# Linear attention's weight transposes: v's chunks moved into the MLP before, the others into a PSUM bank of their own, copies shared out

**Profile.** How to read it: one execution, slowest core, us unless ns; L and a number is a source line. 1 busy time by engine, 2 the same in 40 slices (tenths; PEclk the granted TensorE clock), 3 DMA queues, 4 the chain that set the end, 5 groups by cost and what they waited for, 6 DMA issues and landing times.

```text
span 3849.0 us, 61686 instructions; the slowest of 8 cores (3815.9 to 3849.0 us)
## 1 busy us (share of the span) xinstructions
PE 3337.9 (87%) x19909; PEld 1625.3 (42%) x20256; DVE 1746.5 (45%) x3423; ACT 1275.7 (33%) x2474; POOL 991.6 (26%) x1071
## 2 busy tenths in 40 slices
PE   2888699997896999987788979959999889689999
PEld 1444344443453444433444434524444345334444
DVE  2788422213885322233355558853222278732222
ACT  2666211113663211113343346621111166421110
POOL 3333332212333331101000123333212133333120
PEclk8898799998997999987888989979999899889999
DMA  5000591850002956713100210029456100289392
GB/s 98 27 25 10 56 117 17 76 75 1 2 2 23 127 50 79 88 47 47 17 20 17 63 43 2 2 25 133 42 55 79 18 2 2 23 86 90 54 140 77
DMA packets 413563, 188.17 MB, mean 49 GB/s; under 512 B 379414, under 2 KB 379670, under 8 KB 413260
## 3 DMA queue, kind: packets, MB, share of 16 engines
q0 software_dynamic: 394272, 137.63, 35.1%
q1 hardware_dynamic: 18988, 46.59, 3.7%
HBM read 304.77 MB, written 16.79 MB: 84 GB/s over the span
## 4 chain that ended last, share of the span: by engine, by line
PE 76%; DVE 7%; issue 6%; ACT 4%; POOL 3%; DMA 3%; SPq 1%; DVEq 0%; ACTq 0%; POOLq 0%
PE PS L845 30%; PE PS L834 16%; PE PS L718 9%; PE PS L759 3%; PE PS L988 2%; PE PS L785 2%; PE PS L747 2%; PE PS L1014 2%; PE PS L770 2%; PE PS L1002 2%; POOL a_qpb L527 1%; DVE a_at L1174 1%; DMA c_Q<-c_Q 1%; DMA m_w1b<-fw 1%; PE PS L707 1%
## 5 line engine op out<-in xcount | busy, mean ns | idle before, releaser
L845 PE MATMUL PS<-m_ln,m_w1b 128*128 128x512 bf16 x5392 | 1204.1, 382 | 24.0 <-DVE m_ln L1293 7.8
L845 PEld LDWEIGHTS PS<-m_ln,m_w1b 128*128 128x128 bf16 x5504 | 540.6, 98 | 681.6 <-issue 44.2
L1215 DVE SCALAR_TENSOR_TENSOR m_h<-PS,c_b1a,m_gbf 128x512 bf16<-128x512 f32 (+1 forms) x352 | 264.1, 750 | 870.6 <-ACT m_gbf L1577 870.6
L834 PE MATMUL PS<-m_w2b,m_h 128*128 128x512 bf16 (+1 forms) x2756 | 615.7, 379 | 3.6 <-issue 0.6
L1577 ACT ACTIVATE m_gbf<-PS,c_b1g 128x512 bf16<-128x512 f32 (+1 forms) x352 | 241.8, 687 | 971.9 <-PE PS L845 971.8
L573 POOL DMA_DIRECT2D m_w1b<-fw x352 | 310.2, 889 | 964.0 <-PE PS L845 961.8
L1540 ACT ACTIVATE a_ex<-PS,a_mx 128x640 bf16<-128x640 f32 (+4 forms) x512 | 373.2, 730 | 222.8 <-DVE a_mx L1166 179.9
L718 PE MATMUL PS<-a_wqkv,a_xs 128*128 128x512 bf16 x1473 | 390.9, 400 | 33.6 <-issue 10.1
L834 PEld LDWEIGHTS PS<-m_w2b,m_h 128*128 128x128 bf16 (+1 forms) x2816 | 266.2, 98 | 347.7 <-issue 44.1
L1166 DVE TENSOR_REDUCE a_mx<-PS 128x1 f32<-128x640 f32 (+4 forms) x512 | 375.3, 734 | 45.8 <-PE PS L750 35.7
L1174 DVE TENSOR_TENSOR a_at<-PS,c_maskf 128x640 bf16<-128x640 bf16 (+4 forms) x512 | 228.9, 447 | 220.2 <-PE PS L759 215.8
(11 more groups left out here) (156 smaller groups left out, 3257.0 us busy)
## 6 DMA issues: line engine op xcount, KB each, us to landing
m_w1b<-fw POOLq DMA_DIRECT2D x336, 256.0 KB, 7.2
m_w2b<-fw POOLq DMA_DIRECT2D x84, 256.0 KB, 14.4
a_wqkv<-fw_qkv POOLq DMA_DIRECT2D x32, 384.0 KB, 13.7
n_xio<-x SPq DMA_DIRECT2D x16, 512.0 KB, 3.6
x_xr<-x SPq DMA_DIRECT2D x16, 512.0 KB, 4.7
x2spill<-c_X SPq DMA_DIRECT2D x16, 512.0 KB, 2.7
x_xr<-x2spill SPq DMA_DIRECT2D x16, 512.0 KB, 5.2
y<-c_X SPq DMA_DIRECT2D x16, 512.0 KB, 6.3
```

Source lines behind the costliest of these rows:

```text
L834: i = e.matmul(reg, self.h2[0:kj, j, tt * 128:(tt + 1) * 128], self.w2b[0:kj, j, oh * 512:(oh + 1) * 512], start=(j == 0), stop=(j == NH - 1))
L845: i = e.matmul(reg, w[:, fc, :], self.ln2[:, fc, off:off + 512], start=(fc == 0), stop=(fc == NF - 1))
L1215: e.scalar_tensor_tensor(self.h2[0:wj, j, th * 512:(th + 1) * 512], self.pa[r % 3][0:wj, :], self.b1a_pp[0:wj, l * NH + j:l * NH + j + 1], ...
```

**Old kernel.**

- time, median of 3 runs: 3848.93 us
- the profiled execution's own time: 3850.74 us
- its span (slowest core, core 2): 3849.0 us
- spans of the eight cores: 3815.9 to 3849.0 us
- busy: TensorE, VectorE, ScalarE, GpSimd: 87%, 45%, 33%, 26% of the span
- chain that ended last: TensorE 76%, VectorE 7%, issue 6%, ScalarE 4%

**Reference program.**

```python
qkv = x @ w_qkv.T + b_qkv                 # x = LN(x): 2048 x 1024, w_qkv: 3072 x 1024
q, k, v = to_heads(jnp.split(qkv, 3, axis=-1))      # 16 heads of 64
q_prime = elu(q) + 1.0
k_prime = elu(k) + 1.0
kv_cumsum = jnp.cumsum(einsum('bhtd,bhte->bhtde', k_prime, v), axis=2)
context = einsum('bhtd,bhtde->bhte', q_prime, kv_cumsum)
norm = einsum('bhtd,bhtd->bht', q_prime, jnp.cumsum(k_prime, axis=2))
out = context / (norm[..., None] + 1e-6)
return out @ w_out.T + b_out
```

**Patch.** The eight chunks of v come first in the order of loading. TensorE transposes one behind each of the last eight tiles of the MLP of cl = 1 (`pe_wv`), and ScalarE copies it out of bank 7. All other chunks are transposed into bank 6 (`PU`), with a pair of semaphores of their own (`l_puw`, `l_pu`), and no longer stand in the order of bank 7. In a step VectorE copies the second chunk, ScalarE the first and the third; before, ScalarE copied all three. The statistics of four token tiles instead of two are taken in the MLP's last tiles; those of later quarters are taken at the end of steps p = 1 to 4 instead of behind the mask of steps 2 to 5, and ScalarE's root of the variance is a function of its own. Before the first step, v's products are interleaved with the transposes of tokens and of the remaining four chunks. The bias of v is loaded ahead of that of q and k. (Left out below: the list of semaphore names, which gains `l_puw` and `l_pu`.)

```diff
--- before.py
+++ after.py
@@ -85,7 +85,9 @@
 LWB = 3
 LWP = 6
 
-LCH = ([("qk", 16 + i) for i in range(4)] + [("qk", 0), ("qk", 8)] + [("qk", 20 + i) for i in range(4)] + [("qk", 1), ("qk", 9)])
+
+LCH = [("qk", 16 + i) for i in range(8)] + [("qk", 0), ("qk", 8), ("qk", 1), ("qk", 9)]
+NV = 8
 for _p in range(NF):
     LCH += [("o", _p)] + ([("qk", _p + 2), ("qk", _p + 10)] if _p < 6 else [])
 
@@ -106,17 +108,14 @@
 
 def lin_pt_order():
 
-    uses = [("w", 0), ("w", 1), ("ln", 0), ("w", 2), ("w", 3), ("ln", 1), ("ln", 2), ("ln", 3)]
-    uses += [("w", c) for c in range(4, 12)]
+    uses = [("w", c) for c in range(NV)] + [("ln", n) for n in range(4)]
     for st in range(LSTEPS):
         q, p = st // NF, st % NF
         uses.append(("k", st))
         if st:
             uses.append(("o", st - 1))
-        uses += [("w", c) for c in lin_chunks(st)[0:2]]
         if q < 3 and 3 <= p < 7:
             uses.append(("ln", (q + 1) * QN + p - 3))
-        uses += [("w", c) for c in lin_chunks(st)[2:3]]
     uses.append(("o", LSTEPS - 1))
     return {u: n for n, u in enumerate(uses)}
 
@@ -319,7 +318,7 @@
         self.PS = es.enter_context(nc.psum_tensor("PS", [128, 4096], F32))
         self.bank = bank = [self.PS[:, 512 * i:512 * (i + 1)] for i in range(8)]
         self.tb = [b.bitcast(BF16) for b in bank]
-        self.PT = self.tb[7]
+        self.PT, self.PU = self.tb[7], self.tb[6]
 
         self.sreg = [self.PS[:, 0:640], self.PS[:, 1024:1664]]
         self.avr = [b[:, 320:385] for b in bank[4:6]]
@@ -557,7 +556,7 @@
         elif cl == 1:
 
             e.wait_ge(s["mm1"], (cl + 1) * 2 * NU)
-            self.pool_w(e, 0, LWP)
+            self.pool_w(e, 0, 12)
 
     def pool_w1(self, e, cl, nw, upto):
 
@@ -590,12 +589,12 @@
     def pool_lin(self, e):
         s = self.sems
         self.wait_stage(e, ST_LIN)
+        e.dma_start(out=self.vb[:], in_=self.ab_qkv[2048:3072].unsqueeze(0).broadcast_to([128, 1024])).then_inc(s["l_vb"], 16)
         with self.nc.allow_non_contiguous_dma("small"):
             e.dma_start(out=self.bqk[:], in_=self.ab_qkv[0:2048].rearrange("(c p) -> p c", p=128),
                         allow_slow_non_contiguous=True).then_inc(s["abr"], 16)
-        e.dma_start(out=self.vb[:], in_=self.ab_qkv[2048:3072].unsqueeze(0).broadcast_to([128, 1024])).then_inc(s["l_vb"], 16)
         e.dma_start(out=self.aorow[:], in_=self.ab_out.unsqueeze(0)).then_inc(s["aor"], 16)
-        nw = self.pool_w(e, LWP, 12 + LWB)
+        nw = self.pool_w(e, 12, 12 + LWB)
         for st in range(LSTEPS):
             p = st % NF
             nw = self.pool_w(e, nw, min(len(LCH), 12 + LWB + 3 * st))
@@ -618,10 +617,17 @@
             kind, i = LCH[nw]
             src = self.aw_out[i * 128:(i + 1) * 128, :] if kind == "o" else self.aw_qkv[i * 128:(i + 1) * 128, :]
             if w_before(nw) is not None:
-                e.wait_ge(s["l_ptw"], PT_ORD["w", w_before(nw)] + 1)
+                self.wait_wT(e, w_before(nw))
             e.dma_start(out=self.w_slot(nw), in_=src).then_inc(s[f"l_wst{w_place(nw)}"], 16)
             nw += 1
         return nw
+
+    def wait_wT(self, e, c):
+
+        if c < NV:
+            e.wait_ge(self.sems["l_ptw"], PT_ORD["w", c] + 1)
+        else:
+            e.wait_ge(self.sems["l_puw"], c - NV + 1)
 
 
     def pe(self, e):
@@ -834,6 +840,8 @@
                         i = e.matmul(reg, self.h2[0:kj, j, tt * 128:(tt + 1) * 128], self.w2b[0:kj, j, oh * 512:(oh + 1) * 512],
                                      start=(j == 0), stop=(j == NH - 1))
                 i.then_inc(s["mm2"], 1)
+                if g and cl == 1:
+                    self.pe_wv(e, tt)
                 if g == 0 and tt in LN_TILE:
                     b, k = LN_TILE[tt]
                     self.pe_lnpair(e, cl, b, k)
@@ -874,21 +882,17 @@
     def pe_lin(self, e):
         s = self.sems
         self.wait_stage(e, ST_LIN)
-        for c in (0, 1):
-            self.pe_w(e, c)
-        self.pe_lnT(e, 0)
-        for c in (2, 3):
-            self.pe_w(e, c)
-        for n in range(1, QN):
+        for n in range(2):
             self.pe_lnT(e, n)
-        for n in range(QN):
+            self.pe_w(e, NV + n)
+        for n in range(2, QN):
+            self.pe_lnT(e, n)
+            self.pe_v(e, n - 2)
+            self.pe_w(e, NV + n)
+        for n in range(2, QN):
             self.pe_v(e, n)
-        for c in (4, 5):
-            self.pe_w(e, c)
         self.pe_qk(e, 0, 0)
         self.pe_qk(e, 0, 1)
-        for c in range(6, 12):
-            self.pe_w(e, c)
         e.wait_ge(s["aor"], 16)
         for st in range(LSTEPS):
             q, p = st // NF, st % NF
@@ -950,13 +954,23 @@
         for n in range(NF):
             self.pe_out(e, LSTEPS - NF + n, self.lob[n % 2])
 
-    def pe_w(self, e, c):
+    def pe_wv(self, e, c):
         s = self.sems
         e.wait_ge(s[f"l_wst{w_place(c)}"], 16 * w_count(c))
-        e.wait_ge(s["l_pt"], PT_ORD["w", c])
+        if c:
+            e.wait_ge(s["l_pt"], PT_ORD["w", c])
         for fc in range(NF):
             i = e.transpose(self.PT[:, fc * 128:(fc + 1) * 128], self.w_slot(c)[:, fc * 128:(fc + 1) * 128], self.ident[:])
         i.then_inc(s["l_ptw"], 1)
+
+    def pe_w(self, e, c):
+        s = self.sems
+        e.wait_ge(s[f"l_wst{w_place(c)}"], 16 * w_count(c))
+        if c > NV:
+            e.wait_ge(s["l_pu"], c - NV)
+        for fc in range(NF):
+            i = e.transpose(self.PU[:, fc * 128:(fc + 1) * 128], self.w_slot(c)[:, fc * 128:(fc + 1) * 128], self.ident[:])
+        i.then_inc(s["l_puw"], 1)
 
     def pe_lnT(self, e, n):
         s = self.sems
@@ -979,7 +993,7 @@
         s = self.sems
         q, p = st // NF, st % NF
         if st < NF:
-            e.wait_ge(s["l_pt"], PT_ORD["w", LCH.index(("qk", NF * qi + p))] + 1)
+            e.wait_ge(s["l_pu"], LCH.index(("qk", NF * qi + p)) - NV + 1)
         e.wait_ge(s["l_pt"], PT_ORD["ln", q * QN + 3] + 1)
         if st:
             e.wait_ge(s["l_ae"], 2 * st - 1 + qi)
@@ -1008,6 +1022,9 @@
         s = self.sems
         q, i4, oh = n // 8, n // 2 % 4, n % 2
         e.wait_ge(s["l_pt"], PT_ORD["o", q * NF + NF - 1] + 1)
+        if n == 0:
+
+            e.wait_ge(s["l_pu"], len(LCH) - NV)
         if n:
             e.wait_ge(s["l_res"], n - (n > LSTEPS - NF))
         for fc in range(NF):
@@ -1229,7 +1246,7 @@
                     e.tensor_tensor(xo, reg, xo, ALU.add).then_inc(s["m_res"], 1)
                 if g and cl % 2:
                     self.dve_fin(e, cl, t)
-                if g and cl == 1 and tt < 2:
+                if g and cl == 1 and tt < 4:
                     self.dve_lstat(e, tt)
                 if g == 0 and tt == 0:
                     self.dve_nrm(e, cl, 2)
@@ -1297,25 +1314,21 @@
     def dve_lin(self, e):
         s = self.sems
         self.wait_stage(e, ST_LIN)
+        self.dve_lnT(e, 0)
         e.memset(self.Sst[:], 0.0).then_inc(s["l_init"], 1)
-        for i4 in range(QN):
+        for i4 in range(2):
             e.memset(self.v1l[:, i4, :].rearrange("p (h u) -> p h u", u=65)[:, :, 64:65], 1.0)
-        self.dve_w(e, 0)
-        self.dve_lnT(e, 0)
-        self.dve_lstat(e, 2)
-        self.dve_w(e, 2)
         self.dve_lnT(e, 1)
-        self.dve_lstat(e, 3)
-        self.dve_lnT(e, 2)
-        self.dve_lnT(e, 3)
+        for i4 in range(2, QN):
+            e.memset(self.v1l[:, i4, :].rearrange("p (h u) -> p h u", u=65)[:, :, 64:65], 1.0)
         e.wait_ge(s["l_vb"], 16)
-        for n in range(QN):
+        for n in range(2, QN):
+            self.dve_lnT(e, n)
+            self.dve_v(e, n - 2)
+        for n in range(2, QN):
             self.dve_v(e, n)
-        self.dve_w(e, 4)
         self.dve_qk(e, 0, 0)
         self.dve_qk(e, 0, 1)
-        for c in (6, 8, 10):
-            self.dve_w(e, c)
         for st in range(LSTEPS):
             q, p = st // NF, st % NF
             b = st % 2
@@ -1323,8 +1336,6 @@
             e.tensor_tensor(self.lat[:].rearrange("p (c u) -> p c u", u=128),
                             self.lat2all.rearrange("p (c u) -> p c u", u=128),
                             self.maskl[:].unsqueeze(1).broadcast_to([128, 8, 128]), ALU.mult).then_inc(s["l_atm"], 1)
-            if q < 3 and 2 <= p < 6:
-                self.dve_lstat(e, (q + 1) * QN + p - 2)
             if p % 2 == 0 and st >= NF + 2:
                 self.dve_ln2(e, (st - NF) // 2 - 1)
             if st + 1 < LSTEPS:
@@ -1342,10 +1353,14 @@
                 e.tensor_tensor(steps[k + 1], self.ldsb[:, k * 65:(k + 1) * 65], steps[k], ALU.add).then_inc(s["l_S"], 1)
             if st + 1 < LSTEPS:
                 self.dve_qk(e, st + 1, 1)
+            if len(lin_chunks(st)) > 1:
+                self.dve_w(e, lin_chunks(st)[1])
             if q < 3 and 3 <= p < 7:
                 self.dve_lnT(e, (q + 1) * QN + p - 3)
             if st + QN < 4 * NF:
                 self.dve_v(e, st + QN)
+            if q < 3 and 1 <= p < 5:
```

(54 more changed lines are left out.)

**Estimate beforehand.** The prediction took the stage to be bound by TensorE, kept waiting and then run at a lower clock. Its terms, 22 + 35 + 24 = 81 us, were cut to 72: 3777 us, range 3750 to 3815.

**After the run.** Run time went down by 2.9%.

The changed kernel takes 3739.1 us, against 3850.7 us for the kernel before in the same rounds: a ratio of 0.9714 (95% interval 0.9702 to 0.9726), 111.6 us less. That is outside the forecast range of 3750 to 3815 us, on the fast side. Two of the six executions of each kernel were 2.9 to 5.8% longer, those of the changed kernel with one die at a lower granted clock; without them the medians are 3736.9 and 3848.6 us, 111.8 apart, and what follows compares undisturbed executions alone, of which the first three experiments have one each, the profiled one.

A forecast was written before the change was run, and what follows sets the result against it.

The forecast's parts named there:

- 24 us for steps 8 to 31: Steps 8 to 31: statistics a step earlier give back some 12 us in each of two groups of five steps.
- the prediction's first sentence: In this stage TensorE does most work but is kept waiting, and after each wait runs at a lower granted clock.
- the term for steps 0 to 7: Steps 0 to 7: second bank removes the chunk's wait for the output's copy; 35 us saved, part of it clock.
- The discount from 81 to 72 us: Whole kernel: summed gain of 81 us lowered to 72 as likeliest, since removed waits often return behind another engine.
- the case that got 0.41: Whole kernel: faster by over 2%, chance 0.41.
- The entry: MLP's last matmul to first step's transposes: 54.7 us to about 28, 27 saved; MLP grows about 5; net 22.
- The fear that the time might end near 3840: Steps 0 to 7: VectorE's additional copy may delay each step as bank 7 did, leaving only the entry's gain.
- the prediction's own terms: Gains of 22 us at the entry with the MLP, 35 in steps 0 to 7, 24 in steps 8 to 31.

The follow-up runs named there:

- the first three experiments: Changed kernel with statistics back in the old place: 3786.8 us; kernel before with early statistics alone: 3784.9 us; changed kernel with one bank: 3769.1 us.

**Why the gain was larger than forecast.**

**The main cause.** The kernel became 111.6 us faster (3850.7 to 3739.1), and the largest share of it comes from a part of the change that its name does not mention: VectorE takes the statistics of the next quarter's tokens a step earlier. Done alone in the kernel before, this took 60 us off (3844.9 to 3784.9); taken back alone from the changed kernel, it cost some 50 (3786.8, beside 3739.1 for the whole change and 3737.1, in the same rounds as 3786.8, for the change without VectorE's copies). On core 3 it alone brought steps 8 to 31 from 304.9 to 258.2 us, where the whole change brings them to 257.9, and steps 0 to 7 from 141.0 to 127.4.

How it works can be read in one step of the trace. Step 12 of the kernel before, core 3 (start us, duration, engine and line, operation; in brackets how long the engine stood idle before it, and what released it; other rows of the step are left out):

```profile
1951.77 0.58 ACT L1620 COPY l_ktm<-PS 128x512 bf16<-128x512 bf16 x1 [5.94 <-PE PS L899]
1954.98 0.15 DVE L1059 TENSOR_SCALAR c_lnb<-c_lnb 128x1 f32<-128x1 f32 x1
1955.22 0.29 ACT L1437 ACTIVATE c_lnb<-c_lnb,c_cc 128x1 f32<-128x1 f32 x1 [2.88 <-DVE c_lnb L1059]
1958.72 0.58 ACT L1648 COPY l_lofm<-PS 128x512 bf16<-128x512 bf16 x1
1959.45 0.61 PE L966 MATMUL PS<-c_ident,l_lncast 128*128 128x128 bf16 x8 [3.29 <-ACT l_lofm L1648]
1959.89 3.56 PE L1002 MATMUL PS<-l_wtv,l_ln1a 128*128 128x512 bf16 x8
```

ScalarE copies k out and then stands idle for 2.88 us until VectorE's last statistic is there. Only then can it do the root, the scaling and, behind further work, the copy of the output, and that copy frees bank 7 for the token transposes, for which TensorE has waited 3.29 us. The product of v behind this wait then runs at half the clock: 3.56 us. The same step after the change:

```profile
1884.64 0.59 ACT L1639 COPY l_ktm<-PS 128x512 bf16<-128x512 bf16 x1 [5.86 <-PE PS L903]
1885.13 0.30 ACT L1452 ACTIVATE c_lnb<-c_lnb,c_cc 128x1 f32<-128x1 f32 x1
1888.63 0.58 ACT L1673 COPY l_lofm<-PS 128x512 bf16<-128x512 bf16 x1
1889.36 0.61 PE L980 MATMUL PS<-c_ident,l_lncast 128*128 128x128 bf16 x8 [0.32 <-ACT l_lofm L1673]
1889.80 1.89 PE L1016 MATMUL PS<-l_wtv,l_ln1a 128*128 128x512 bf16 x8
```

The root follows the copy of k at once, the wait is 0.32 us and the product takes 1.89. The step goes from 16.33 to 11.67 us, 4.66 less: 2.97 of wait and 1.67 of clock. In step 10, which has no token transposes, TensorE waits in the same way 3.2 us for GpSimd's copy of the state (`l_Sb`), and 0.2 after.

**The step of the prediction that failed: 24 us for steps 8 to 31.** The prediction named the late statistics and expected some 12 us back in each of the two groups of five slow steps, though it had just set 78 us for such a group against 54 undisturbed, a difference of 24. The 12 us are about the waits alone. That part was right: they fell by 11.9 us in a group (13.1 to 1.2). But the groups lost 20.8 and 23.3 us, since the same 398 matmuls kept TensorE busy for 65.1 and 67.6 us before and for 56.2 after, at a granted clock of 1.00 instead of 0.87 and 0.83. The step that failed is thus the size of this term: the clock that the waits cost was put at nothing, although the prediction's first sentence names it and the term for steps 0 to 7 has it in. These 9 to 11 us a group were to be had from the rows at hand: they showed five steps at a clock of 0.87 with 63.9 us of busy time, and four others at 1.00 with 42.4, which makes 53 for five. With the two groups at 44 us and 3 more in the other steps the term is 47, not 24.

**The discount from 81 to 72 us.** The prediction added up 81 us and took 9 off, because removed waits often come back behind another engine. None came back there: on core 3 the waits of steps 8 to 31 fall from 31.3 us in all to 7.6, none over 1.3. With 47 in the place of 24 and no discount the sum is 104 us, beside the 107.3 of core 3's spans. The likeliest time, 3777 us, was 1.9% below the kernel before, and so a gain within 2% got the larger chance (0.57); the measured 2.9% lies in the case that got 0.41.

**The entry: right.** Net 22 us were forecast, 27 off the entry and 5 on the MLP. Measured on core 3: 25.9 off (51.4 to 25.5), and the MLP's last eight tiles 3.3 longer (77.5 to 80.8) for seven chunks at 0.47 us each; the eighth runs while VectorE finishes the last tile. The forecast had taken a chunk's whole duration, 0.61 us, but the matmul behind it starts 0.46 us after the chunk does. That most of the gain comes from v's chunks is argued from the traces and not shown: no run moved them alone, and the statistics of four tiles, the order of loading and the interleaving changed at the same place. In the run with the later statistics alone, where the entry is that of before, it is 54.7 us on core 3; with one bank and everything else changed it is 30.5, so some 5 of the 26 us are the second bank's.

**Steps 0 to 7: the size right, the reason half right.** Forecast were 35 us, measured 37.2 (141.0 to 103.8). The prediction gave the wait for the output's copy to the second bank alone. With the statistics alone and one bank, this wait fell from 19.9 to 9.9 us and the steps to 127.4; with one bank and everything else changed they took 125.4. The bank is worth some 22 us of the 37 once the statistics come early, and the statistics 9 once the bank is there (112.4 without them; 9 to 14 on the eight cores): without them TensorE no longer waits for the bank but 8.8 us for ScalarE's copy of the step's first chunk, which is late for the same reason.

**The fear that the time might end near 3840: far too large.** The named danger was that VectorE's additional copy, in front of the division, would delay each of steps 0 to 7. In these steps on core 3 the scores wait 8.8 us in all for the division before, after, and with that copy back on ScalarE. With it back the ratio to the kernel before is 0.9715 instead of 0.9714, though steps 0 to 7 are 2 to 6 us shorter on each core. The figure did not follow from the prediction's own terms either: with the 22 us of the entry alone the time would be 3827.

**What stays open.** On core 3 steps 8 to 31 lost 3 us outside the two groups, most of it in the last steps, whose durations differ from core to core; no run singles them out. The medians differ by 4 us more than core 3's spans.

**What to carry to other kernels.**

Where TensorE waits for a buffer, follow the engine that frees it one step further back: here the bank looked scarce, and half of the wait for it in steps 0 to 7 (19.9 to 9.9 us) was a copy that stood in ScalarE's queue behind a small statistic of VectorE. Price a short wait that repeats by what stands behind it as well: compare the busy time of the same number of matmuls in a stretch with waits and in one without, and add that difference to the waits. Moving a small producer a step earlier in its engine's order was worth more here (60 us alone) than a second buffer (some 30, once that was done); after that, the share of copies between VectorE and ScalarE made no difference to the time.

**What the runs showed of the hardware.**

Waits far shorter than the work around them went here with a lower granted clock when they came in every step. In step 1 of the changed kernel TensorE waits only 1.25 us for the division, and the product behind it takes 3.52 us, the next one 1.89 (core 3):

```profile
1745.80 0.41 PE L910 MATMUL PS<-l_lqf,l_lkf 64*128 64x128 bf16 x8 [1.25 <-DVE l_lotm L1373]
1746.22 3.52 PE L1002 MATMUL PS<-l_ln1a,l_wt 128*128 128x512 bf16 x8
1750.61 1.89 PE L1002 MATMUL PS<-l_ln1a,l_wt 128*128 128x512 bf16 x8
```

So a wait of 1.25 us is followed by some 1.6 us lost to the clock. In steps 1 to 7 of core 3 the product behind this wait takes 2.93 to 3.52 us, and the mean clock of steps 0 to 7 is 0.88. It is not certain each time: in step 11 of the kernel before, a wait of 3.29 us is followed by a product of v of 1.89 us, and in step 12 the same wait by one of 3.56. What decides between the two was not tested.

```profile
1944.81 0.61 PE L966 MATMUL PS<-c_ident,l_lncast 128*128 128x128 bf16 x8 [3.29 <-ACT l_lofm L1648]
1945.25 1.89 PE L1002 MATMUL PS<-l_wtv,l_ln1b 128*128 128x512 bf16 x8
```

The Trainium skill, "TensorE: Matmul & The Clock Gate", section "A second HAM failure mode: psum-queue depth-cycling", describes a kernel that cycles through PSUM banks and whose small idle gaps between groups of matmuls make the clock go back and forth between half and full rate. The traces here agree in this: a product of eight matmuls takes 3.52 or 3.56 us behind two of the waits shown and 1.89 elsewhere, about the levels of 1.2 and 2.4 GHz.
